# A vision-transformer tower on one core: position sums moved to TensorE, and one transfer fewer before the experts

### Which function is being tuned?

```python
h = patches @ W_proj.T + b_proj + pos_emb        # class token ahead of each image
h = h + attention(layernorm(h))                  # 4 heads, causal, with a memory term
xn = layernorm(h) * gamma + beta
top_v, top_i = top_k(xn @ router_w.T, 2)         # 8 experts, each token to two
buf[slot] = xn[tokens]                           # each expert holds at most 185 tokens
y = (silu(buf @ w_gate.T) * (buf @ w_up.T)) @ w3.T
h = h + sum of the two y's of a token, weighted
```

### Which lines change?

Four things are altered, beside their semaphores.

- **Position sum.** `embed` adds `pos` as one more product, identity times `pos`, at the head of a group's products (group 0: at their end). VectorE takes its statistics straight from PSUM, and ScalarE copies the bank to `h` (`copy_h`). On VectorE `split_x(g + 2)` now stands behind the statistics.
- **Weight splits.** ScalarE splits the query and key weights behind `copy_v(0)` and `copy_v(1)`, VectorE at groups 4 and 5.
- **Last transfer.** The rows of the last group's second choice are copied to partitions 64 to 100 of `rowbuf`, their rows in the table to the same partitions of `dest`, and GpSimd sends both choices in one transfer of 112 rows, 38 of which point outside the table and are dropped. Eleven transfers are waited for.
- **Unread products.** `keep_busy` makes six passes, and one product of 128 columns stands between `turn_x(0)` and the first `gate_up`.

```diff
@@ embed(g), TensorE @@
+                if g >= 1:
+                    pe.matmul(o, ident[0:G_ROWS, 0:G_ROWS], pos[:, :], start=True, stop=False)
                 for k in range(KE):
...
                 if g == 0:
                     pe.wait_ge(in_ident, 16)
+                    pe.wait_ge(pos_done, 1)
+                    mm = pe.matmul(o, ident[0:G_ROWS, 0:G_ROWS], pos[:, :], start=False, stop=True)
+                mm.then_inc(embed_done, 1)
@@ TensorE, ahead of the experts @@
-            keep_busy(7)
+            keep_busy(6)
             turn_x(0)
+            pe.matmul(bank[7][:, 0:128], w12[0][:, 0:P], w12[0][:, 0:128], start=True, stop=True)
@@ ScalarE @@
+            def copy_h(g):
+                R = ROWS[g]
+                act.wait_ge(stats_read, g + 1)
+                act.activation(h[0:R, g, :], bank[g % 2][0:R, 0:D], ACT.Copy).then_inc(h_copied, 1)
...
-                if t in (0, 1, 2):
-                    split_w((2, 0, 1)[t])
+                if t < GROUPS:
+                    copy_h(t)
+                if t == 0:
+                    split_w(2)
...
                 if t >= 3:
                     copy_v(t - 3)
+                if t in (3, 4):
+                    split_w(t - 3)
@@ VectorE, embedding @@
                 dve.wait_ge(embed_done, g + 1)
-                if g == 0:
-                    dve.wait_ge(pos_done, 1)
-                dve.tensor_tensor(h[0:R, g, :], bank[g % 2][0:R, 0:D], pos[0:R, :], ALU.add).then_inc(h_copied, 1)
+                dve.bn_stats(stats[0:R, g, :], bank[g % 2][0:R, 0:D]).then_inc(stats_read, 1)
+                dve.wait_ge(stats_read, g + 1)
+                then(dve.bn_aggr(mv1[0:R, g, :], stats[0:R, g, :]))
+                dve.tensor_scalar(var1[0:R, g:g + 1], mv1[0:R, g, 1:2], EPS, None, ALU.add).then_inc(var1_done, 1)
                 if g + 2 < GROUPS:
                     split_x(g + 2)
-                dve.wait_ge(h_copied, g + 1)
-                then(dve.bn_stats(stats[0:R, g, :], h[0:R, g, :]))
-                then(dve.bn_aggr(mv1[0:R, g, :], stats[0:R, g, :]))
-                dve.tensor_scalar(var1[0:R, g:g + 1], mv1[0:R, g, 1:2], EPS, None, ALU.add).then_inc(var1_done, 1)
-                if g in (1, 3, 4):
-                    split_w((1, 3, 4).index(g))
+                if g in (1, 4, 5):
+                    split_w((1, 4, 5).index(g))
@@ VectorE, rank(g) and send(g) @@
+                if g == GROUPS - 1:
+                    second = rowbuf[SECOND_AT:SECOND_AT + R, g, :]
+                    dve.tensor_copy(second[:, 0:TOPI_AT], rowbuf[0:R, g, 0:TOPI_AT])
+                    dve.tensor_copy(second[:, TOPI_AT:TOPI_AT + 8].bitcast(U32), rowbuf[0:R, g, TOPI_AT:TOPI_AT + 8].bitcast(U32))
...
+                if g == GROUPS - 1:
+                    with nc.allow_low_precision(reason="whole row numbers, one of them not zero"):
+                        dve.tensor_reduce(dest[0:R, g, 0:1], placed[0:R, 0:1, :], AX_X, ALU.add)
+                        dve.tensor_reduce(dest[SECOND_AT:SECOND_AT + R, g, 0:1], placed[0:R, 1:2, :], AX_X, ALU.add).then_inc(dest_done, 1)
+                    return
@@ GpSimd, send(g) @@
-                n = -(-ROWS[g] // 16) * 16
+                choices = TOPK if g < GROUPS - 1 else 1
+                n = -(-G_ROWS // 16) * 16
...
-                for k in range(TOPK):
+                for k in range(choices):
```

More of the change, by code:

```diff
@@ L33 @@
 NS = CAP
+SECOND_AT = 64
 TILE_SLOTS = (P, NS - P)
@@ L183, in vit_tower @@
         h_copied = sem("h_copied")
+        stats_read = sem("stats_read")
         rowbuf_set = sem("rowbuf_set")
@@ L320, in _ @@
                 sp.dma_start(out[g * G_ROWS:g * G_ROWS + ROWS[g], :], h2[0:ROWS[g], g, :]).then_inc(h2_stored, 16)
-            sp.wait_ge(rows_sent, 16 * 2 * GROUPS)
+            sp.wait_ge(rows_sent, 16 * (TOPK * GROUPS - 1))
             for e in range(EXPERTS):
@@ L355, in embed @@
                         pe.wait_ge(wp_lo_done, k // (KE // 2) + 1)
-                    pe.matmul(o, x_hi[g % 2][:, k, :], wp_hi[:, k, :], start=(k == 0), stop=False)
+                    pe.matmul(o, x_hi[g % 2][:, k, :], wp_hi[:, k, :], start=(g == 0 and k == 0), stop=False)
                     pe.matmul(o, x_hi[g % 2][:, k, :], wp_lo[:, k, :], start=False, stop=False)
-                    mm = pe.matmul(o, x_lo[g % 2][:, k, :], wp_hi[:, k, :], start=False, stop=(k == KE - 1))
+                    mm = pe.matmul(o, x_lo[g % 2][:, k, :], wp_hi[:, k, :], start=False, stop=(g >= 1 and k == KE - 1))
+                if g == 0:
+                    pe.wait_ge(in_ident, 16)
+                    pe.wait_ge(pos_done, 1)
+                    mm = pe.matmul(o, ident[0:G_ROWS, 0:G_ROWS], pos[:, :], start=False, stop=True)
                 mm.then_inc(embed_done, 1)
@@ L362, in turn_hn @@
                 R = ROWS[g]
-                if g == 0:
-                    pe.wait_ge(in_ident, 16)
                 pe.wait_ge(hn_done, g + 1)
@@ L858, in _ @@
             act.activation(unused[:, :], area_row[:, :], ACT.Silu)
-            act.wait_ge(rows_sent, 16 * 2 * GROUPS)
+            act.wait_ge(rows_sent, 16 * (TOPK * GROUPS - 1))
             for lo, hi in ((P, P + LANES[1]), (P + LANES[1], NS)):
@@ L906, in norm1 @@
                 dve.wait_ge(rstd1_done, g + 1)
+                dve.wait_ge(h_copied, g + 1)
                 dve.tensor_scalar(hn[0:R, g, :], h[0:R, g, :], mv1[0:R, g, 0:1], rstd1[0:R, g:g + 1],
@@ L986, in _ @@
             dve.wait_ge(rowbuf_set, 1)
-            dve.tensor_copy(rowbuf[0:G_ROWS, :, TOKEN_AT], token_info[:, :])
+            then(dve.tensor_copy(rowbuf[0:G_ROWS, :, TOKEN_AT], token_info[:, :]))
+            last, R = GROUPS - 1, ROWS[GROUPS - 1]
+            dve.tensor_copy(rowbuf[SECOND_AT:SECOND_AT + R, last, TOKEN_AT:TOKEN_AT + 1], token_info[0:R, last:last + 1])
             dve.tensor_copy(before_bf[:, :], before[:, :])
```

### What did one profiled run look like?

How to read it: one execution, slowest core, us unless ns; L and a number is a source line. 1 busy time by engine, 2 the same in 40 slices (tenths; PEclk the granted TensorE clock), 3 DMA queues, 4 the chain that set the end, 5 groups by cost and what they waited for, 6 DMA issues and landing times.

```text
span 230.4 us, 3652 instructions
## 1 busy us (share of the span) xinstructions
PE 211.0 (92%) x1349; PEld 188.3 (82%) x1349; DVE 85.5 (37%) x289; ACT 75.9 (33%) x223; POOL 45.8 (20%) x46
## 2 busy tenths in 40 slices
PE   0996989999999797999999999999999999999960
PEld 0686988767757545999999999999999999999960
DVE  7668976769867710132112111111111111111120
ACT  3435153677421500253313322222232222232310
POOL 3012300000165640000050040220220400500504
PEclk9999999999999978899999999999999999999996
DMA  6774998542023227750670860960931923200301
GB/s 226 225 238 120 293 344 291 213 193 77 23 70 98 76 60 192 231 239 0 239 312 0 311 249 3 364 215 11 410 138 46 434 87 104 91 0 0 36 1 18
DMA packets 10762, 36.17 MB, mean 157 GB/s; under 512 B 3406, under 2 KB 6816, under 8 KB 8568
## 3 DMA queue, kind: packets, MB, share of 16 engines
q1 hardware_dynamic: 7894, 32.88, 39.7%
q0 software_dynamic: 2336, 2.13, 4.9%
q10 hardware_dynamic: 514, 0.92, 1.2%
HBM read 31.42 MB, written 5.35 MB: 160 GB/s over the span
## 4 chain that ended last, share of the span: by engine, by line
PE 79%; DVE 7%; DMA 4%; POOL 3%; issue 3%; ACT 1%; POOLq 1%; ACTq 0%
PE bank L614 36%; PE bank L626 17%; PE bank L596 3%; PE bank L519 2%; DMA wp_sb<-in 2%; PE bank L506 2%; PE bank L392 2%; POOL token_rows L1178 2%; PE bank L475 1%; DVE x_lo L913 1%; PE bank L639 1%; PE bank L461 1%; PE bank L487 1%; DMA rows_in<-token_rows 1%; PE bank L435 1%
## 5 line engine op out<-in xcount | busy, mean ns | idle before, releaser
L614 PE MATMUL bank<-xb,w 128*128 128x185 f32 x512 | 93.1, 326 | 0.7 <-DVE xb L1117 0.7
L614 PEld LDWEIGHTS bank<-xb,w 128*128 128x128 f32 x512 | 83.5, 193 | 1.2 <-issue 0.8
L1141 DVE TENSOR_TENSOR hid<-bank,sg 128x185 f32<-128x185 f32 x64 | 22.4, 351 | 107.6 <-ACT sg L834 107.6
L834 ACT ACTIVATE sg<-bank 128x185 f32<-128x185 f32 x64 | 20.9, 327 | 91.2 <-PE bank L614 91.2
L626 PE MATMUL bank<-hid,w 128*128 128x185 f32 x256 | 50.2, 319 | 0.0
L1195 POOL DMA_INDIRECT out<-yw,slot_token x16 | 23.9, 1495 | 119.8 <-ACT yw L854 110.5
L626 PEld LDWEIGHTS bank<-hid,w 128*128 128x128 f32 x256 | 42.1, 189 | 0.0
L1178 POOL DMA_INDIRECT token_rows<-rowbuf,dest x12 | 11.6, 965 | 6.2 <-DVE dest L1086 3.2
L356 PE MATMUL bank<-wp_hi,x_hi 128*111 128x256 f32 x36 | 11.5, 320 | 0.5 <-DVE x_lo L913 0.5
L357 PE MATMUL bank<-wp_lo,x_hi 128*111 128x256 f32 x36 | 10.6, 296 | 0.0
L358 PE MATMUL bank<-wp_hi,x_lo 128*111 128x256 f32 x36 | 10.6, 295 | 0.0
(11 more groups left out here) (150 smaller groups left out, 250.8 us busy)
## 6 DMA issues: line engine op xcount, KB each, us to landing
w<-in SPq DMA_DIRECT2D x8, 2048.0 KB, 10.2
w<-in SPq DMA_DIRECT2D x8, 1024.0 KB, 4.9
x_flat<-in SPq DMA_DIRECT2D x6, 333.0 KB, 5.5
token_rows<-rows_in SPq DMA_DIRECT2D x1, 1728.0 KB
rows_in<-token_rows SPq DMA_DIRECT2D x8, 144.0 KB
wp_sb<-in ACTq DMA_DIRECT2D x2, 384.0 KB, 5.2
out<-h SPq DMA_DIRECT2D x5, 111.0 KB
w_sb<-in SPq DMA_DIRECT2D x2, 256.0 KB, 5.9
```

The lines of the kernel that those rows point to most:

```text
L614: mm = pe.matmul(o, w[:, part, k, :], xb[b][:, k, :], start=(k == 0), stop=(k == KD - 1))
L834: act.activation(sg[:, step % 2, :], bank[GU_BANK[step % len(GU_BANK)]][:, 0:NS], ACT.Silu).then_inc(silu_done, 1)
L1141: dve.tensor_tensor(hid[:, step % 4, :], bank[GU_BANK[step % len(GU_BANK)]][:, NS:2 * NS], sg[:, step % 2, :], ALU.mult).then_inc(hid_done, 1)
```

### How long did it take before?

| what | value |
|---|---|
| timed executions, median (lowest, highest) | 230.68 us (230.31, 230.92) |
| profiled execution | 232.26 us, its span 230.4 us |
| TensorE products busy | 211.0 us, 92% of the span |
| VectorE, ScalarE, GpSimd busy | 85.5, 75.9, 45.8 us |
| mean granted TensorE clock | 0.977 |

### Faster or slower?

Change in run time: -0.71%.

The changed kernel took 229.12 us (median of six timed runs, 228.91 to 229.49); the kernel before, on the same chip, 231.01 us (six runs, 230.31 to 232.08). The ratio is 0.9929 with a 95% interval of 0.9905 to 0.9953: 1.6 us faster, 0.7% with ends of 0.5 and 0.95%. The forecast was 227.7 us, within 226.9 to 229.9. Some runs of most kernels, before's among them, were disturbed (a lower clock, spans of 231 to 236 us); they are left out of all that follows.

What follows compares the result with a forecast made beforehand. The prediction took TensorE to bound most of the span, with waits in the embedding, GpSimd's transfers ending the routing, and clock falls. Position sum 0.5, transfer 0.8 and clock 1.7 make 3.0 us: 230.68 to 227.7, range 226.9 to 229.9.

Steps and rivals of the forecast that it cites:

- The clock term: Start of the experts' products: granted clock no longer falls to half under `gate_up`; 1.7 us won, ends 0 and 1.9.
- Rival B: Clock gains nothing: TensorE still idles twice, or (second half) timed runs had no second fall; 229.4 us, chance 0.27.
- the short product: Between turning and `gate_up`: some 0.2 us within 0.64 us of TensorE idle time; clock expected to stay at 1.00.
- The position sum: Embedding: TensorE stops waiting ahead of values one to three, fourth values at 29.3 against 29.80; 0.5 us won.
- Rival E: Embedding: new products just fill TensorE's waits, so the first term is 0; 228.2 us, within the forecast's range.
- One transfer: End of routing: one issue of 1.19 us goes, landing 0.4 longer; 0.8 us won, ends 1.2 won and 0.8 lost.
- Six passes: Unread products before the turning: six passes end near 86.3, ahead of the rows, so they cost nothing.
- the forecast's own sign of being wrong: At the turning of the rows: the prediction is wrong if the turning waits for the unread products.
- C: Six passes end too soon, TensorE idles 2.3 us before the rows, clock falls; 229.4 to 230.4 us, chance 0.10.
- D: As C, but clock low over two stretches, 6.8 us, under `gate_up`; 231.1, or 231.7 with small first terms; chance 0.05.
- The sum: Whole kernel: 0.5 + 0.8 + 1.7 = 3.0 us won, taken off the timed median of 230.68 us.

### Why was the prediction right or wrong, point by point?

**The clock term was mis-sized: the step that failed.** The prediction took "1.7 us won" off the median of the timed runs, with a fall in the one profiled execution as its ground. The price was right: executions with the fall take 231.91 us in the mean, those without 230.29, so 1.62. But only 21 of 91 have it. The change removes it, as far as twelve executions without one show, which is worth 1.62 x 21/91 = 0.37 us in the mean. So the term is 1.3 us short of the 1.7. The prediction saw that the profile stood 1.58 above the median, "nearly the price of a fall", and still subtracted the term from that median. That was Rival B's second half, at 229.4; 229.12 was measured, inside the stated range only since the range also held Rival B. A time between 227.7 and 229.4, for a fall in a part of the runs, the prediction named beside B and gave no chance of its own. Against B the prediction held that the timed runs lay within 0.6 us; there were three, and with a share of 21 in 91 all three miss the fall in (70/91)^3 = 0.45 of cases.

The clock changes at other places from execution to execution: the products reached full pace between 8.84 and 11.37 us, and the fall near the unread products came at 77.5 in one profile and at 80.4 in another. The Trainium skill (TensorE: Matmul & The Clock Gate, Part 1) says that the switching isn't tied to a kernel's start; the traces agree.

**The mechanism of that term was wrong in one part.** I put the short product forward as what holds the clock up. Without it nothing changed; with it, but with longer idle time ahead of the turning, the fall came back in three kernels. In the profiles the idle time ahead of the turning was 0.64, 0.73, 0.85, 1.48 and 1.57 us where the fall followed, and 0 to 0.59 in all where it didn't. Two edits that filled this time left no fall (none of 10 and none of 9), each too few to exclude chance. All runs together do: in the eight kernels whose profile shows no fall, none of 69 executions has the span of one; in before and the four whose profile shows one, 34 of 126 have (the run with eight passes not counted). So what helped was the transfer, which brought the rows forward to the end of the unread products. Which execution of a kernel with idle time gets the fall isn't settled, and these numbers set no bound: only the profiled executions show their idle time.

**The position sum: 0.5 forecast, none found in the traces** (18.13 us before, 18.16 with it; as timed 0.9987, 0.9958 to 1.0016). The arithmetic held: 29.3 forecast, 29.16 measured. The baseline didn't: 29.80 was an execution with half-speed products up to 11.37, in an ordinary one it is 29.26. What VectorE gains by the statistics, 0.57, the key split takes back, 0.60, as the prediction itself placed it. That is Rival E's price, 0, with another cause: TensorE gains, then waits again.

**One transfer: 0.8 forecast, 0.97 measured** in the traces, 1.1 (0.5 to 1.7) timed alone, which holds the missing falls and the late turnings too. The landing grew by 0.23 in place of the 0.4 that I took. Beside copies of 0.29 and 0.16 us a transfer's issue took 0.94, as without them. Of the rule in the Trainium skill (SBUF — State Buffer, Who interferes with whom), by which such copies may hold a port that GpSimd needs, nothing was seen at these copies. The first transfer, beside a VectorE write, took 1.15 us again (at 63.43); no run tells whether by the write or by being the first. The last `dest` was there at 79.79, 1.55 us ahead of the last issue, so the copies' delay stayed hidden as forecast.

**Six passes**: forecast to cost nothing; they win some 0.8 us in the executions in which seven run furthest past the rows (229.43 against 229.12 in the median). But the sum let the clock fall only at 79.7. Where it falls sooner, six passes too run past the rows, and the forecast's own sign of being wrong, a turning that waits for unread products, stands in the changed kernel's second profile, at some 0.3 us. **Rivals C and D** weren't seen: with six passes the products ended 0.54 us ahead of the rows or past them; with five, which leave 1.57 us, the fall that C feared came in three of nine.

**The sum**: transfer 0.97 and the clock's mean 0.37 make 1.34 of the 1.54 between the means of all executions (230.67 of 91 and 229.13 of 12). The remaining 0.2 wasn't taken apart; executions of before that reach full pace late (0.4 in the one that was profiled), and those in which its seven passes run past the rows, would both add to it.

### What carries over to other kernels?

A profile is one execution. Before a stall in it goes into a forecast of the median, compare its time with the timed runs: if it stands above them by the price of that stall, most of them don't have it, and the stall counts by its share. Compare baselines from a point that the inputs set, such as a first landing, and look whether early products already run at full pace.

A resource that is freed moves the chain to the next instruction placed in the gap: the same edit that took 0.57 us off VectorE put 0.60 back there. Look at what stands between the freed place and the first waiter, on each engine that it passes.

### What did the runs show of the hardware that I had not expected?

- The granted clock reads 1.00 from 9.3 to 11.3 us in both profiles of before, with 11 products in the one and 19 in the other: ahead of the first change the view doesn't show half speed, the length of the products does (0.41 and 0.28 us).

```profile
9.30:11.30 2.00, 2.00 (x11) 1.00 0.63 185
```

```profile
9.30:11.30 2.00, 2.00 (x19) 1.00 0.55 179
```

- GpSimd's `rstd` took 1.15 to 1.21 us beside VectorE's split of `x` with the position sum on TensorE (four groups of the run with the sum alone), 0.93 beside a split of weights, and 0.54 to 0.57 in before, ahead of a waiting VectorE: the overlap that the change makes is paid for in part on GpSimd.
